# Later requests for the other heads' factors, keys of the first stack on two queues, and all chunks split before the scores, in an attention and experts kernel on one core

### Which function is being tuned?

```python
x = x + attn(layernorm(x))     # 16 heads of 8, rotary, causal, relative bias by bucket
x = x + ffn(layernorm(x))      # router, top 2 of 8 experts, capacity 512, fallback

att = jnp.einsum('bhid,bhjd->bhij', q, k) + bias[None]
att = att * (1.0 / math.sqrt(D))
att = jnp.where(causal[None, None], att, -jnp.inf)
y = jnp.einsum('bhij,bhjd->bhid', softmax(att), v)
```

### Which lines change?

1. ACT's `LOAD` asks for b_all only. The factors of heads 4 to 7 are asked for on SP behind stack 1, those of heads 8 to 15 behind stack 2. `FLIP` waits for one landing up to j = 3, for both from j = 4.
2. Of the first stack's keys SP loads the piece r = 0 of a half; the four DMAs of r = 1 and 2 are issued by ACT (`KLOAD` 0 and 1 in PROLOGUE), which waits for the same store.
3. Chunks 2 and 3 get split buffers of their own: `part_third`, and `part_fourth` in the place of `one_slot`, which is used only for the last tokens. `take_high` waits for no store any more, and the sixteen pieces HI, REST, MID, LO of chunks 2 and 3 move from EXTRAS into PROLOGUE, ahead of the first scores.
4. FLIP and VP get letters of their own (F, V), and all strings of ORDER are new. The first two flips now stand after the third and the sixth block of scores, not behind the first turned block. The rest of EXTRAS is as it was.

```diff
 ORDER = [
-    "SSSSSSSMSSSSSTSTSTTTSTTTSSTSSTSTSASAAMSSASTTSTSTSTTTAMTSTTSTSTSTSTASTTSTTSATSTSTSTTTAASTSTST",
+    "SSSFSSSFSMSSSSTTSTTSTSTTVTSTTTSVSSASSASASFMASSFSTTTSTVTTSTTSTASVTTSTTSATSTTSTAMTSTTSTTSTASTTSTTSAAS",
...
-            ("REST", 1, 1), ("LO", 1, 0), ("PROJ", 2, 0), ("MID", 1, 1), ("LO", 1, 1), ("ADD", 2, 0), ("PROJ", 2, 1),
-            ("PROJ", 3, 0), ("PROJ", 3, 1), ("ADD", 2, 1), ("ADD", 3, 0), ("ADD", 3, 1)]
+            ("REST", 1, 1), ("LO", 1, 0), ("PROJ", 2, 0), ("KLOAD", 0), ("MID", 1, 1), ("LO", 1, 1), ("ADD", 2, 0),
+            ("PROJ", 2, 1), ("PROJ", 3, 0), ("PROJ", 3, 1), ("ADD", 2, 1), ("HI", 2, 0), ("HI", 2, 1), ("REST", 2, 0),
+            ("KLOAD", 1), ("ADD", 3, 0), ("ADD", 3, 1), ("MID", 2, 0), ("HI", 3, 0), ("HI", 3, 1), ("REST", 2, 1),
+            ("LO", 2, 0), ("MID", 2, 1), ("REST", 3, 0), ("LO", 2, 1), ("MID", 3, 0), ("REST", 3, 1), ("LO", 3, 0),
+            ("MID", 3, 1), ("LO", 3, 1)]
...
+        part_third = sb("part_third", [P, 2, 3, CW], BF16)
+        part_fourth = one_slot[:, 0:3, :].rearrange("p a c -> p (a c)").bitcast(BF16).rearrange("p (i r c) -> p i r c", i=2, r=3)
+        for i in range(2):
+            part_f[i] += [part_third[:, i, :, :], part_fourth[:, i, :, :]]
...
+        def load_k_rows(eng, n, buf, halves, r, done):
+            row = 3 * D * r
+            eng.dma_start(stack_rows(k_stack, buf, row, (3 - r) * D, halves),
+                          part_rows(k_parts, n, r, 3 - r, halves)).then_inc(done, 16)
+            if r:
+                eng.dma_start(stack_rows(k_stack, buf, row + (3 - r) * D, r * D, halves),
+                              part_rows(k_parts, n, 0, r, halves)).then_inc(done, 16)
...
                 sp.wait_ge(first_out[1], 16 * (c + 1))
-                load_k(0, 0, (c,), half_in[c])
+                load_k_rows(sp, 0, 0, (c,), 0, half_in[c])
...
             load_stack(1)
+            load_tiles(sp, f_all, g_vec, HG, HG, factors_rest)
...
             load_stack(2)
+            load_tiles(sp, f_all, g_vec, 2 * HG, H - 2 * HG, factors_rest)
...
-                if c >= 2:
-
-                    act.wait_ge(first_out[i], 32)
-                    act.wait_ge(next_out, NEXT_OUT)
-                    act.wait_ge(parts_out[c - 2], REST_OUT)
-                act.activation(part_f[i][c % 2][:, 0, :], qk_of[c][i], ACT.Copy).then_inc(part_hi, 1)
+                act.activation(part_f[i][c][:, 0, :], qk_of[c][i], ACT.Copy).then_inc(part_hi, 1)
...
                     load_tiles(act, b_all, r_vec, HG, H - HG, toep_rest)
-                    load_tiles(act, f_all, g_vec, HG, H - HG, factors_rest)
+                elif kind == "KLOAD":
+
+                    act.wait_ge(first_out[1], 16 * (what[1] + 1))
+                    for r in (1, 2):
+                        load_k_rows(act, 0, 0, (what[1],), r, half_in[what[1]])
...
-                    pe.wait_ge(factors_in if j < 2 else factors_rest, 16)
+                    pe.wait_ge(factors_in if j < 2 else factors_rest, 16 if j < 4 else 32)
```

59 lines of the change are left out of this document (25 added, 34 removed).

### What does the profiler show before the change?

The page is one execution under the profiler, slowest core; times in us unless marked ns, Lnnn a source line. Parts: engine busy times, 40 slices in busy tenths (PEclk is TensorE's granted clock), DMA queues, the critical chain, the costliest instruction groups (busy, mean ns, idle before and its releaser), DMA issues.

```text
span 411.5 us, 7210 instructions
## 1 busy us (share of the span) xinstructions
PE 372.1 (90%) x2494; PEld 182.3 (44%) x2494; DVE 313.7 (76%) x719; ACT 219.6 (53%) x428; POOL 270.4 (66%) x243
## 2 busy tenths in 40 slices
PE   8986789999999999999989989999987479999891
PEld 2432344445435435455534623543343355566540
DVE  3795898877887878888898799779668837757546
ACT  1660155776866866766867775675884303233120
POOL 8367067478758988667777765989851644666630
PEclk9998999999999999999999998999999979999996
DMA  9495494302734203982403300000650122232136
GB/s 233 107 302 140 94 198 80 69 2 51 145 80 79 42 2 58 284 219 50 71 3 57 63 2 1 9 18 20 216 158 8 47 77 49 80 102 73 46 121 217
DMA packets 31660, 37.75 MB, mean 92 GB/s; under 512 B 5829, under 2 KB 26117, under 8 KB 31301
## 3 DMA queue, kind: packets, MB, share of 16 engines
q1 hardware_dynamic: 25578, 30.19, 31.2%
q0 software_dynamic: 2240, 4.21, 3.3%
q10 hardware_dynamic: 3808, 2.92, 2.5%
HBM read 28.84 MB, written 12.75 MB: 101 GB/s over the span
## 4 chain that ended last, share of the span: by engine, by line
PE 72%; DVE 15%; DMA 4%; issue 3%; POOL 2%; ACT 2%; SPq 1%; DVEq 0%; POOLq 0%; ACTq 0%
PE ps_slot L1037 14%; PE ps_av L1160 13%; PE ps_st L1130 13%; PE ps_slot L1041 5%; DVE neg_max L1402 5%; PE ps_slot L1240 4%; PE ps_st L1230 3%; PE ps_st L981 3%; PE ps_st L1139 2%; PE ps_slot L1211 2%; PE ps_av L1232 2%; PE ps_st L1232 2%; PE ps_slot L1191 2%; DVE probs L1436 1%; DMA q_parts<-part_all 1%
## 5 line engine op out<-in xcount | busy, mean ns | idle before, releaser
L927 ACT ACTIVATE probs<-ps_st 128x512 f32<-128x512 f32 (+1 forms) x304 | 157.9, 577 | 85.6 <-PE ps_st L1130 83.4
L1402 DVE TENSOR_REDUCE neg_max<-ps_slot 128x1 f32<-128x640 f32 (+7 forms) x176 | 174.4, 1027 | 32.8 <-PE ps_slot L1041 30.2
L734 POOL TENSOR_TENSOR probs<-probs,f_all 128x960 f32<-128x960 f32 (+2 forms) x65 | 123.7, 1905 | 8.4 <-ACT probs L927 3.4
L1037 PE MATMUL ps_slot<-k_stack,q_stack 128*128 128x512 bf16 (+3 forms) x384 | 101.5, 331 | 9.4 <-DVE neg_max L1402 4.5
L1130 PE MATMUL ps_st<-q_stack,k_stack 128*128 128x512 bf16 (+3 forms) x384 | 96.3, 329 | 0.5 <-DMA q_stack<-max_rows 0.5
L1160 PE MATMUL ps_av<-probs,v_all 128*9 128x512 f32 (+3 forms) x768 | 76.0, 488 | 1.9 <-DVE probs L1436 1.8
L731 POOL TENSOR_SCALAR_AFFINE_SELECT probs<-probs 128x512 f32<-128x512 f32 x58 | 36.9, 637 | 54.7 <-ACT probs L927 54.4
L1041 PE MATMUL ps_slot<-b_all,flip_b 128*128 128x240 bf16 (+2 forms) x288 | 65.5, 253 | 0.0
L1037 PEld LDWEIGHTS ps_slot<-k_stack,q_stack 128*128 128x128 bf16 x384 | 35.0, 98 | 52.7 <-issue 13.7
L1130 PEld LDWEIGHTS ps_st<-q_stack,k_stack 128*128 128x128 bf16 x384 | 34.1, 99 | 41.1 <-ACT probs L927 25.0
L744 POOL DMA_INDIRECT slots<-token_rows,slot_no x32 | 35.2, 1099 | 25.0 <-DVEq L1615 11.3
(11 more groups left out here) (208 smaller groups left out, 421.6 us busy)
## 6 DMA issues: line engine op xcount, KB each, us to landing
q_stack<-q_parts SPq DMA_DIRECT2D x21, 192.0 KB
slots<-in_c_rows_dram SPq DMA_DIRECT2D x4, 528.0 KB, 10.2
parts<-in_c_rows_dram SPq DMA_DIRECT2D x4, 512.0 KB, 11.1
q_stack<-parts SPq DMA_DIRECT2D x4, 512.0 KB, 5.5
k_stack<-k_parts SPq DMA_DIRECT2D x14, 128.0 KB
probs<-slots SPq DMA_DIRECT2D x6, 264.0 KB, 3.2
f_all<-g_vec ACTq DMA_DIRECT2D x1, 1536.0 KB, 11.4
q_parts<-part_all SPq DMA_DIRECT2D x16, 96.0 KB, 3.7
```

The costliest lines, as they stand in the source:

```text
L734: pool.tensor_tensor(pr, pr, f_of[:, n % (H // HG), :, fo:fo + hi - lo], ALU.mult).then_inc(near_done, 1)
L927: act.activation(probs[:, u % PBUF, heads[0]:heads[-1] + 1, c0:512], src.rearrange("p (g c) -> p g c", g=len(heads)), ACT.Exp, scale=SCALE ...
L1037: pe.matmul(ps_slot[:, slot, o + lo:o + hi], q_stack[:, buf, t // MT, g, t % MT * P:(t % MT + 1) * P], k_stack[:, buf, lo // CW, g, 0:hi - ...
L1402: dve.tensor_reduce(neg_max[:, t // MT, heads[0]:heads[-1] + 1, t % MT], src, AX.X, ALU.max, negate=True).then_inc(slot_used, 1)
```

### How fast was the old version?

| what | us |
|---|---|
| timed runs (3) | median 417.8, 414.93 to 419.45 |
| profiled execution, its own time | 413.8 |
| its span, first to last instruction | 411.5 |
| busy: PE / DVE / POOL / ACT | 372.1 / 313.7 / 270.4 / 219.6 |
| first block of scores on PE | 36.8 |
| first exponential on ACT | 49.2 |
| mean granted clock of PE | 0.974 of 2.4 GHz |

### What was expected?

Bound: until about 60 us waiting for first scores, then DVE's maxima; afterwards, until the token work, a queue of matmuls on PE. Terms -2.6 - 0.8 + 0 - 1.6 = -5.0 took median 417.8 to 412.8; range 408.5 to 418.

### Did it help?

Run time went down by 1.4%.

The changed kernel takes 411.3 us (median; 410.4 to 412.4), the kernel before 418.2 beside it (414.9 to 419.5). The ratio is 0.986, with a 95% interval of 0.982 to 0.991: faster by 1.4%, 5.7 us, between 3.7 and 7.6 (the two medians lie 6.9 apart, inside that interval). Predicted were 5.0 us. Left out of all ratios are four executions of 487 to 624 us, with a mean clock of 0.56 to 0.74 (of the kernel before, e4, e9 and e11), and five more that are over 1.5% above the fastest of their kernel. The profiled execution took 411.42 us (span 409.0), that of before 413.8 (411.5): the two traces differ by 2.4 us only.

The account below looks back on a forecast made before the run.

Parts of the forecast that it names:

- Term 1: Start: later factors and keys on two queues bring the first scores earlier, -2.6 us (-1.5 to -3.4).
- start hardly moves: Rival on the first stores: slow for their own sake, not from traffic; start -0.7, total 417.1 us; chance 0.11.
- Term 2: First score stage, 38 to 60 us: DVE idle time taken back by early splits and moved flips, -0.8 us.
- new wait: At the second turned block: PE stands 1.7 us until the first factor evacuation is through, replacing a wait of the same size.
- DVE is idle some 1.0 us: After the first maxima: DVE runs out of scores while PE waits for the factor evacuation, some 1.0 us.
- Term 3: From 60 to 100 us: POOL and ACT work leaves a stretch where PE is full, 0 us (-1 to 0).
- Hidden: Moved factor loads on SP's queue: 512 KB take 2.6 us but cost nothing unless they meet max rows, then up to 1.5.
- wait on factors or max rows: Sign of being wrong: PE waits on max rows, or on factors behind stack 1 or 2; no size given.
- Term 4: New order in the token work: three maxima instead of five cut PE's idle and low-clock time, -1.6 us (-3.5 to +1.5).
- second regime: From 60 us until the token work: a queue of matmuls with PE full, where a microsecond gained at the start stays gained.
- only the start counts: Rival: terms 2 and 4 come to nothing, only the start gains, -2.4 us to 415.4; chance 0.24.
- slower: Rival at the first exponentials: splits hold them up on ACT, last copy ending after about 51.3; +3.7 to 421.5; chance 0.10.

Follow-up runs that it names:

- e4: Kernel before with only the new order strings, flips and value blocks placed by them; splits, factors and key queue as before: ratio 0.993.
- e9: Kernel before with the other heads' factors asked for behind stacks 1 and 2, and flips 4 to 7 moved to later groups: ratio 1.002.
- e11: e7 with the 512 KB of factors asked for behind the second max rows, and flips 2 and 3 later: ratio 0.988, median 411.5 us.
- e3: Kernel before with only the first stack's keys 1 and 2 loaded by ACT, factors still early: ratio 0.999.
- e12: Changed kernel with all of the first stack's keys loaded on SP alone: ratio 0.989.
- e8: Changed kernel with the 1,536 KB of other heads' factors back on ACT's queue ahead of the first stores: ratio 0.992.
- e2: Kernel before with only the other heads' factors asked for later, on SP behind stacks 1 and 2: ratio 1.010.
- e1: Kernel before run again with no edit: ratio 0.999, median 418.2 us; its profiled execution took 420.1 us.
- e7: Changed kernel with the last five split items of chunk 3 behind the second flip, so factor evacuations come first: ratio 0.985.
- e6: Changed kernel with the splits of chunks 2 and 3 back behind their turned blocks, in buffers of their own: ratio 0.990.
- e5: Changed kernel with the old order strings and the old places of flips and value projections: ratio 1.019.
- e10: Changed kernel with the old order of scores, turned scores and products, and flips 4 to 7 late: ratio 0.999.

### Why the prediction came out, point by point

**Term 1, the start: right, in mechanism and size.** Predicted: first score at 34.2, 2.6 us earlier; measured 34.10, and 2.8 earlier by distance (10.42 against 7.60). The stores landed faster still than the 2.5 us taken (1.8, just under the lower bound of 1.9). The second queue gives nothing that can be measured (e3, e12), as the 0.1 to 0.3 said. The rival "start hardly moves" is refuted by e8 and e2: the store's landing changes between 4.9 and 1.8 us with the factor load alone (in e1, where the store is asked for 2.7 us later beside the same load, it is 4.0).

**Term 2, the first score stage: right up to the new wait, then too kind.** The turned block was predicted for 46.9 and came at 46.96; PE's stand of 1.7 measured 1.54; the half clock of 38 to 42 went. The step that failed is "DVE is idle some 1.0 us": it was 2.24 + 0.74, and behind PE's pause the granted clock was 0.64 and then 0.51 from 46 to 50, which the sum did not count. DVE's idle time from 38 to 60 is 0.28 + 3.89 = 4.2 us, where it was 3.0: the term was +1.1 in this trace and not -0.8. What it costs in the end is little. e7 takes the wait away and the time stays; e6 takes it away and is no faster either (median 413.2), and PE then stands 2.1 us for the max rows. In the changed kernel the max rows are asked for 1.9 us later than in e7 and find the DMA engines idle; part of what the wait costs comes back there.

**Term 3, 60 to 100: the size was right for this kernel, the reason wasn't.** "Hidden" was argued from the load's own place on SP's queue. It is hidden only because the new order moves the flips: with the flips where they stood it costs PE 5.1 and 4.5 us (e2, e5) and turns the change into a loss of 1 to 2%. I had listed the flips' new places under DVE's idle time only, and never asked when flip 4 needs the 1,024 KB. The late "wait on factors or max rows" stood among the signs of being wrong; it had to be in the working, since it is what couples two parts of the change. The moved flips have a price too, which the working put at nothing: run where PE is full they cost some 2 us more than in the first group (the marks above). The new order has these flips in the same place, so there the price is part of what e4 measures. The 1.5 us for a load that meets the max rows was priced about right: 1.77 and 2.1 in e7 and e6. In the changed kernel they don't meet; its one wait for max rows, 0.44 us at 128.76, has no factor load near it, and e8 with early factors has it too (0.64).

**Term 4, the order: right in sign, too small.** -1.6 was taken; e4 measures 2.9 us (1.3 to 4.5). The place was right: from 240 to 260 the granted clock is 1.00 and PE is busy 18.4 to 19.3 us in all seven traces of the new order. In the old order it is 16.9 to 17.3 at 0.83 (e1, e2, e3, e9, e10), 17.8 at 0.91 in the trace ahead of the prediction, and 17.2 in e5, there at 1.00. The two maxima less show as well: from the start of the choice to the first slot number 8.3 us in five traces of the new order, 10.1 in e6 and e7 (the long step under e7), 10.4 in the old one (9.8 in e5). The size came from a trace that went through the token work about 2 us better than e1 and e3. How the 2.9 us divide between the token work, the flips and the other groups is not shown.

**The sum.** Terms added to -5.0; measured -5.7 by the ratio. But they don't add as I added them. The order alone gives 0.7% (e4), late factors with flips moved and the old order nothing (e9, e10), both together 1.4%. The start's gain needs the flips moved, and moving them has its price: in e9 and e10 the 2 to 3 us gained at the start are gone by the eighth mark, 1.2 to 1.6 us of them in PE's waits on max rows and on f_all, some 2 us in flips run where PE is full. e4 has the moved flips too, so its 0.7% is what is left after their price, and on top of it the early start gives its 2.5 us (e8 against the changed kernel). So in the second regime "a microsecond gained at the start stays gained" holds for the changed kernel, and failed for the old order with the flips moved. The agreement of total and forecast is in part luck: an overrated Term 2 and an underrated Term 4 cancel.

The rival "only the start counts" (415.4) is refuted by e4, "slower" by ACT's last copy, which ended at 46.4 and not after 51.3; POOL's subtractions took 1.15 to 1.17 us there.

### What carries over to other kernels?

A load that is moved back must be followed to its first reader in the program's order, not only to its place in the queue: the same move gained about 0.6% in the new order and cost 1% with the reader left where it stood. And a reader that is moved out of its way costs its full length where its engine is full, though it was half hidden before (here some 4 us against 2 for four flips). A small transfer on which an in-order engine waits (here 96 KB of parts, 4 KB of max rows) should not be asked for behind or beside a megabyte that nobody needs yet. And one profiled execution is one draw: take the execution's own time against the median of the runs, and where it lies at the edge, hold a disputed stretch against a second trace before pricing it.
